# Query and key weights by column halves, tokens from another queue, and a new order of the first conversions

### What does this kernel compute?

```python
x = x + attn0(layernorm(x), w_qkv, b_qkv, w_out, b_out)
def attn0(hidden_states, w_qkv, b_qkv, w_out, b_out):
    qkv = hidden_states @ w_qkv + b_qkv            # 512 -> 3 x 512, 16 heads of 32
    q, k, v = jnp.split(qkv.reshape(B, S, NH, 3 * HD).transpose(0, 2, 1, 3), 3, axis=-1)
    scores = jnp.einsum('bhqd,bhkd->bhqk', q, k) / np.sqrt(HD)
    scores = jnp.where(causal, scores, -10000.0)
    ctx = jnp.einsum('bhqk,bhkd->bhqd', jax.nn.softmax(scores, axis=-1), v)
    return ctx.transpose(0, 2, 1, 3).reshape(B, S, H) @ w_out + b_out
```

### What was edited?

Query and key weights are laid out in HBM and SBUF so that a half of a load is a half of the output columns (all 512 rows). `P` then waits for half `g // 2` alone. The tokens are loaded by ScalarE's DMA queue and not by SyncE's. The order of SyncE's loads changes: first halves of query and key, then the query/key bias, then the second halves; the value bias goes behind load 3, context and output bias behind load 4, the transposed context and gate weights behind load 5. Each bias has a semaphore of its own. ScalarE takes the turned tokens ahead of all conversions and converts loads 2 and 3 later; VectorE takes the lower part of L010 in place of L001, and GpSimd takes L001.

```diff
         "ACT": """
-L000 L010 L011 T0 T1 L020 L001 L021 P10 P00 P11 P01 Z000 L030 L031 c0 Z101 Z110 Z111 P12 P02 R00 Z020 L041 P03
+T0 T1 L000 L010 L001 P10 P00 L011 P11 P01 Z000 L020 L021 Z101 Z110 Z111 P12 P02 R00 Z020 L030 L031 c0 L041 P03
 L040 Z021 R01 Z120 L050 B000 B001 R10 B010 R11 B011 B100 R20 Z030 B101 B110 B111 Z031 P13 C0 Z130 B200 B201 R21
...
         "DVE": """
-N T0 T1 L000 L001 P10 P00 P11 P01 Z001 Z010 Z100 L030 S00 S01 P12 P02 Z011 L031 L051 S10 P03 V1 S11 Z121 L060
+N T0 T1 L000 L010 P10 P00 P11 P01 Z001 Z010 Z100 S00 S01 P12 P02 Z011 L030 L031 L051 S10 P03 V1 S11 Z121 L060
 S20 V0 L070 L061 L071 Q0 S21 P13 C0 Q1 S30 S31 L081 Q2 C1 C2 Q3 C3 L091
...
         "Pool": """
-I M N0 L010 L011 K L020 L021 B0 C0 C1 N1 L120 L121 L130 L131 N2 S N3 L140 L141 L150 L151 L160 L161 B1 N4 N5 L170
+I M N0 K L001 L011 L020 L021 C0 B0 C1 N1 L120 L121 L130 L131 N2 S N3 L140 L141 L150 L151 L160 L161 B1 N4 N5 L170
...
+        self.qk_hi, self.qk_lo = (self.wreg[:, k * n:k * n + n // 2]
+                                  .rearrange("p (w a c n) -> p w a c n", w=2, a=2, c=KC) for k in range(2))
...
-    for i in range(NT):
-        sp.dma_start(m.x[:, i, :], xr[i]).then_inc(s.x_in[i], 16)
-    for n in range(SLOTS):
-        load(n)
-    sp.dma_start(m.bias_qk[:, :, :], dram["attn_bqk"]).then_inc(s.bias_in, 16)
-    sp.dma_start(m.bias_v[:, :, :], dram["attn_bv"].partition_broadcast(P)).then_inc(s.bias_in, 16)
-    sp.dma_start(m.bias_o[:, :, :], dram["attn_bo"].partition_broadcast(P)).then_inc(s.bias_in, 16)
+    for part in range(2):
+        for n in range(2):
+            load_part(n, part)
+        if part == 0:
+            sp.dma_start(m.bias_qk[:, :, :], dram["attn_bqk"]).then_inc(s.bias_qk_in, 16)
+    load(2)
+    load(3)
+    sp.dma_start(m.bias_v[:, :, :], dram["attn_bv"].partition_broadcast(P)).then_inc(s.bias_v_in, 16)
+    load(4)
     sp.dma_start(m.context, dram["ctx"].rearrange("(i p) d -> p i d", p=P)).then_inc(s.context_in, 16)
-    load(3)
+    sp.dma_start(m.bias_o[:, :, :], dram["attn_bo"].partition_broadcast(P)).then_inc(s.bias_o_in, 16)
+    load(5)
     sp.dma_start(m.ct[:, :, :], dram["ctx_t"]).then_inc(s.context_t_in, 16)
     sp.dma_start(m.gate_w[:, :, :], dram["gate_w"]).then_inc(s.gate_w_in, 16)
-    for n in range(4, ATTN_LOAD[1]):
+    for n in range(6, ATTN_LOAD[1]):
         load(n)
...
-            cols = slice(g * P, (g + 1) * P)
+            part, cols = g // 2, slice(g % 2 * P, (g % 2 + 1) * P)
+            if g % 2 == 0:
+
+                pe.wait_ge(*converted(s, a.weights + w, part))
             for c in range(KC):
-                if g == 0 and c % (KC // 2) == 0:
-
-                    pe.wait_ge(*converted(s, a.weights + w, c // (KC // 2)))
...
+def load_scalar(act, m, s, dram):
+
+    xr = dram["x"].rearrange("(i p) d -> i p d", p=P)
+    for i in range(NT):
+        act.dma_start(m.x[:, i, :], xr[i]).then_inc(s.x_in[i], 16)
...
-            act.wait_ge(s.bias_in, 48)
+            act.wait_ge(s.bias_qk_in, 16)
```

More of the change, by code:

```diff
@@ L289, in __init__ @@
         self.x_in = [sem(f"x_in{i}") for i in range(NT)]
-        self.bias_in = sem("bias_in")
+        self.bias_qk_in = sem("bias_qk_in")
+        self.bias_v_in = sem("bias_v_in")
+        self.bias_o_in = sem("bias_o_in")
         self.context_in = sem("context_in")
@@ L467, in load_sync, with load_part, load @@
 def load_sync(sp, m, s, dram, out):
-    xr = dram["x"].rearrange("(i p) d -> i p d", p=P)
-    def load(n):
+    def load_part(n, part):
         name, at, w = LOADS[n]
         source = dram[name][at[0], at[1]] if name == "attn_w" else dram[name][at]
-        for part in range(2):
[L476 to L481, removed]
+        if n >= SLOTS and w == LOADS[n - SLOTS][2]:
+            sp.wait_ge(*converted(s, n - SLOTS, part))
+        elif n >= SLOTS and part == 0:
+            wait_converted(sp, s, n - SLOTS)
+        half = slice(part * w // 2, (part + 1) * w // 2)
+        sp.dma_start(m.stage[:, n % SLOTS, half], source[:, half]).then_inc(s.w_in[n % SLOTS][part], 16)
+    def load(n):
+        for part in range(2):
+            load_part(n, part)
     def stack_context():
@@ L689, in fill @@
                     wait_fill(t)
-            cols = slice(g * P, (g + 1) * P)
+            part, cols = g // 2, slice(g % 2 * P, (g % 2 + 1) * P)
+            if g % 2 == 0:
+                pe.wait_ge(*converted(s, a.weights + w, part))
             for c in range(KC):
-                if g == 0 and c % (KC // 2) == 0:
-                    pe.wait_ge(*converted(s, a.weights + w, c // (KC // 2)))
-                for n, (stat, mov) in enumerate(three(m.w_hi[:, w, c, cols], m.w_lo[:, w, c, cols], m.yt_hi[:, c, :],
-                                                      m.yt_lo[:, c, :])):
+                for n, (stat, mov) in enumerate(three(m.qk_hi[:, w, part, c, cols], m.qk_lo[:, w, part, c, cols],
+                                                      m.yt_hi[:, c, :], m.yt_lo[:, c, :])):
                     ins = nc.tensor.matmul(bank[:, 0:S], stat, mov, start=(c == 0 and n == 0),
@@ L877, in fill @@
             v.wait_ge(s.f_full, f.full)
+            if layer == 0:
+                v.wait_ge(s.bias_v_in, 16)
             nc.vector.tensor_tensor(a.vals[:, at[0], :], bank[:, :], m.bias_v[:, layer, :], ALU.add)\
@@ L948, in bias_pool @@
     if layer == 0:
-        pool.wait_ge(s.bias_in, 48)
+        pool.wait_ge(s.bias_o_in, 16)
     pool.wait_ge(*y_tile_ready(s, norm, NT - 1))
@@ L1709, in _ @@
             def _(act):
+                load_scalar(act, m, s, dram)
                 attention_scalar(act, nc, m, s, 0)
@@ L1748, in kinds @@
     def kinds(w):
-        return np.stack([rows(w[:, k * H:(k + 1) * H]).reshape(P, KC * H) for k in range(4)])
+        whole = [rows(w[:, k * H:(k + 1) * H]) for k in range(4)]
+        halves = [x.reshape(P, KC, 2, H // 2).transpose(0, 2, 1, 3) if k < 2 else x for k, x in enumerate(whole)]
+        return np.stack([x.reshape(P, KC * H) for x in halves])
     def by_kind(w):
```

### Where does the old version spend its time?

One profiled execution on the slowest core, in us unless ns is written; L12 is line 12 of the kernel. 1 busy time (PEld: TensorE's weight loads), 2 busy tenths in 40 slices (PEclk: granted clock), 3 DMA queues, 4 the chain that ended last, 5 costly groups with the idle time before them and its releaser, 6 DMA issues.

```text
span 374.5 us, 6661 instructions; the slowest of 8 cores (368.7 to 374.5 us)
## 1 busy us (share of the span) xinstructions
PE 320.7 (86%) x2664; PEld 214.6 (57%) x2680; DVE 243.4 (65%) x436; ACT 191.0 (51%) x292; POOL 88.1 (24%) x74
## 2 busy tenths in 40 slices
PE   2098898879696959999899898937999999999996
PEld 2067566453584546766455222435967767876783
DVE  3157779867569664758658989593248496663563
ACT  1554677749157651445727877320445727535330
POOL 6492001017910089100000000094000000016500
PEclk9999999999899887999999999985999999999999
DMA  6989899786500009500000000026503655870001
GB/s 139 310 226 303 263 309 348 234 227 236 193 0 2 1 5 315 195 2 2 3 0 2 0 3 0 2 84 186 238 0 109 209 147 212 262 246 0 2 0 56
DMA packets 10846, 47.46 MB, mean 127 GB/s; under 512 B 1584, under 2 KB 1584, under 8 KB 10816
## 3 DMA queue, kind: packets, MB, share of 16 engines
q1 hardware_dynamic: 10816, 47.04, 39.6%
HBM read 45.64 MB, written 0.52 MB: 123 GB/s over the span
## 4 chain that ended last, share of the span: by engine, by line
PE 62%; DVE 18%; DMA 9%; ACT 7%; issue 2%; POOL 1%; SPq 1%; ACTq 0%; DVEq 0%
PE bank L1526 20%; PE bank L1539 9%; DMA sb_stage<-attn_w 6%; PE bank L697 4%; PE bank L1324 4%; PE bank L671 4%; DMA sb_stage<-mlp_w 3%; PE bank L775 3%; DVE sb_y L592 2%; PE bank L1136 2%; PE bank L788 2%; PE bank L611 2%; PE bank L1319 2%; PE bank L1124 2%; DVE sb_rowmax L1400 1%
## 5 line engine op out<-in xcount | busy, mean ns | idle before, releaser
L464 POOL TENSOR_TENSOR sb_wreg<-sb_stage,sb_wreg 128x1024 bf16<-128x1024 f32 (+1 forms) x16 | 38.1, 2395 | 95.4 <-ACT sb_wreg L442 95.4
L1526 PE MATMUL bank<-sb_yhi_reg,sb_freg 128*128 128x256 bf16 x256 | 47.3, 282 | 6.6 <-DVE sb_ylo_reg L1604 6.6
L442 ACT CAST sb_wreg<-sb_stage 128x1024 bf16<-128x1024 f32 (+1 forms) x28 | 33.4, 1230 | 22.4 <-DMA sb_stage<-attn_w 13.2
L599 POOL TENSOR_TENSOR sb_rstd<-sb_var,sb_neghalf 128x1 f32<-128x1 f32 x12 | 8.2, 679 | 131.5 <-DVE sb_var L589 131.4
L1526 PE MATMUL bank<-sb_ylo_reg,sb_freg 128*128 128x256 bf16 x128 | 36.1, 282 | 0.0
L697 PE MATMUL bank<-sb_yhi_reg,sb_wreg 128*128 128x256 bf16 x128 | 26.9, 304 | 9.7 <-DVE sb_ylo_reg L867 9.6
L1526 PE MATMUL bank<-sb_yhi_reg,sb_wreg 128*128 128x256 bf16 x192 | 33.8, 273 | 0.0
L1526 PEld LDWEIGHTS bank<-sb_yhi_reg,sb_freg 128*128 128x128 bf16 x256 | 25.9, 101 | 11.1 <-DVE sb_ylo_reg L1604 6.8
L1574 ACT ACTIVATE sb_work<-bank 128x256 f32<-128x256 f32 x28 | 10.6, 381 | 31.3 <-PE bank L1526 31.3
L1526 PE MATMUL bank<-sb_ylo_reg,sb_wreg 128*128 128x256 bf16 x96 | 26.2, 273 | 0.0
L611 PEld LDWEIGHTS bank<-sb_ident 128*128 128x128 bf16 x384 | 23.1, 101 | 2.2 <-issue 1.4
(11 more groups left out here) (186 smaller groups left out, 723.8 us busy)
## 6 DMA issues: line engine op xcount, KB each, us to landing
sb_stage<-moe_w SPq DMA_DIRECT2D x28, 768.0 KB, 6.3
sb_stage<-mlp_w SPq DMA_DIRECT2D x16, 768.0 KB, 11.7
sb_stage<-attn_w SPq DMA_DIRECT2D x16, 512.0 KB, 8.7
sb_x<-x SPq DMA_DIRECT2D x2, 256.0 KB, 3.1
sb_bias_v<-attn_bv SPq DMA_DIRECT2D x1, 512.0 KB, 12.4
sb_bias_o<-attn_bo SPq DMA_DIRECT2D x1, 512.0 KB, 13.6
sb_selreg<-ctx SPq DMA_DIRECT2D x1, 512.0 KB, 14.1
sb_ct<-ctx_t SPq DMA_DIRECT2D x1, 512.0 KB, 9.8
```

The costliest lines, as they stand in the source:

```text
L442: nc.scalar.copy(there[0], whole).then_inc(s.hi[n], 1)
L464: nc.gpsimd.tensor_tensor(there[1], whole, there[0], ALU.subtract).then_inc(s.lo[n % SLOTS][part], 1)
L1526: ins = nc.tensor.matmul(bank[t % 2][:, 0:S], w[which][:, c, :], y[:, c, :], start=(c == 0 and k == 0), stop=(c == KC - 1 and k == 2))
```

### How fast was the old version?

| | before |
|---|---|
| time, median of 3 | 375.51 us (375.35 to 376.54) |
| profiled execution: its own time | 377.21 us |
| its span (first to last instruction, slowest core) | 374.5 us |
| spans of the cores | 368.7 to 374.5 us |
| busy share of the span: TensorE, VectorE, ScalarE, GpSimd | 86%, 65%, 51%, 24% |
| HBM read | 45.64 MB |
| TensorE's granted clock, mean, by die | 0.962 and 0.963 |

### What did the forecast say?

Arrival and conversion of weights were taken to pace the first attention stage until about 54 us. A gain of 4.8 us, less about 0.8 us at the walls, left 4.0 us: 371.5 us predicted, range 369.3 to 374.1 us.

### Faster or slower?

The kernel now needs 2.6% more time.

| | before | after |
|---|---|---|
| time, median | 376.02 us (375.35 to 377.56) | 386.00 us (385.42 to 386.98) |
| ratio to before, 95% interval | 1 | 1.0263 (1.0224 to 1.0301) |
| profiled execution: slowest core's span | 374.5 us | 384.2 us |
| means over the 8 cores of the profiled execution, us: | | |
| first projection (`P10`) on TensorE | 17.7 | 21.9 |

The change costs 10 us. The means show where: 4.2 us at the first projection, 9.3 at load 5, 10.3 at the first normalisation, and from there the distance stays until the feed-forward (10.5 us); the spans end 9.5 us apart. Nothing after 107 us takes part.

What follows compares the result with a forecast made beforehand.

Steps and rivals of the forecast that it cites:

- The tokens leave PSUM at 8 to 10 us, and a second queue saves up to 0.9 us: First attention stage: ScalarE takes turned tokens before any weight half, not after three; tokens from a second queue save up to 0.9 us.
- The first projection starts at about 13.9 us: TensorE's first projection needs only L000 and L010, 1.5 MB with tokens instead of 2.5 MB; starts 4.8 us earlier than 18.71 us.
- The walls cost 0.8 us of the 4.8 gained, since the weight stream comes earlier: VectorE's fixed-order waits for loads 5 and 7 (40.78, 53.66 us); at 300 GB/s the stream gives 3.6 us back.
- part of it is lost: Slots free earlier, but load 5 waits for GpSimd's last conversion of L001, L011, L020, L021, near 28 us, losing part.
- The strongest way to the other side: GpSimd's 2.1 us conversions delay loads 4 and 5 by 3 us beyond regain; VectorE's wall at 55 us, 377.0 us; slower 0.05.
- From 54 to 100 us nothing changes: After the first attention stage the chain of waits holds no DMA from 54 to 100 us, so the gain should survive.

### Why was the prediction wrong?

Forecast were 371.5 us and a gain of 4.0; measured were 386.0 us and a loss of 10.

- **The tokens leave PSUM at 8 to 10 us, and a second queue saves up to 0.9 us.** This is the step that failed, and the main cause of the outcome. The tokens left PSUM at 14.75 and 17.31 us. On ScalarE's queue, beside weights on SyncE's, they needed 6.9 and 10.7 us to land instead of 3.1. With the tokens put back on SyncE's queue alone the kernel took 380.4 us: 5.6 of the 10 us. With the weights held until the tokens had landed, the first tile was ready at 3.63 us on that same queue, so it is the sharing and not the queue. The Trainium skill, "DMA: Bandwidth & Descriptors", section "Issuing engines are not separate DMA queues", says that DMAs from different issuing engines run on the same 16 DMA engines and interleave. The traces agree with it: on ScalarE's queue the tokens took a median of 3.0 us with SyncE's queue empty, and 6.9 and 10.7 us beside the weights.
- **A second delay of the tokens was not in the sum.** VectorE's normalisation of the second tile took 2.18 us, where the first tile took 0.54, beside a GpSimd memset that the change moved there. In the changed kernel it lies on the chain between the tokens and ScalarE's first conversion, so some 1.6 us of the 17.31 may be its share; no run took it away by itself. It also stands in the kernel with the tokens back, and there the chain goes through the second weight half, which landed only at 12.4 us.
- **Why late tokens were so dear.** In the kernel before, tokens on ScalarE's queue cost nothing (374.8 against 376.0 us, ratio 0.9966), because ScalarE converted three weight halves first. In the changed kernel ScalarE's first conversion slid from 9.8 to 17.8 us behind the tokens. With it slid the lower parts of the value weights, which free the staging slot of load 5, a feed-forward load: it was issued at 34.7 us and not at 25.4, and VectorE, which waits for it in a fixed place of its list, took it at a mean of 49.4 us and not 40.1. The queue alone cost nothing, the other edits alone 4.4 us, and both together 10. The slot of load 5 is not the whole way, though: with its conversions early and the load issued 4.0 us sooner, the time fell by only 1.8 us.
- **The first projection starts at about 13.9 us.** With the tokens in time it did nearly so: 14.7 us, 3.0 us ahead of the kernel before. The mechanism was right, and the arrival of the second weight half (12.4 us, forecast near 11.5) was a little off. It was worth nothing at the end, as the next point shows.
- **The walls cost 0.8 us of the 4.8 gained, since the weight stream comes earlier.** This fell too. Even with the tokens back, VectorE took load 5 at a mean of 41.8 us, 1.7 us later than before, since GpSimd freed its slot at about 28.5 us (25.3 before). That time was forecast ("near 28 us"), but what it does to the wall was waved off as "part of it is lost". The stream did not help: it was to move 300 GB/s from 19 us on, and moved 143 and then 256 in the changed kernel, and 238 and then 304 with the tokens back. VectorE's fixed list then passes the wall on to everyone. Moving the conversion of load 5 behind two score maxima brought 380.4 down to 377.6 us. Putting the biases and the context back in the old order did not help (380.0 us).
- **TensorE's clock was not in the sum.** An early start against a fixed wall makes a pause. In the kernel with the tokens back TensorE stood for 7.26 us, and the granted clock from 42 to 54 us was 0.72 (a mean of 0.71 over the cores, and 0.95 before the change), so part of the stretch ran at 1.2 GHz and not 2.4. With the pause filled by matmuls of no use and VectorE's wait kept, the clock was 1.00 on the slowest core and the time 378.0 us instead of 380.4.
- **The strongest way to the other side** was named as GpSimd's late conversions, which delay the loads by 3 us, with 377.0 us. The delay was there: with the tokens back, load 5 was issued 3.1 us later than before on the slowest cores. But converting the same halves early brought 386.0 only to 384.2 us, and with the tokens back it brought nothing (381.0 against 380.4 us), since ScalarE then waits for those halves itself. The loss of 10 us came mostly by another way.
- **From 54 to 100 us nothing changes.** This held: the distance was 10.3 us at the first normalisation and 10.5 us ahead of the feed-forward.

What stays open: the last 1.6 to 2.0 us that the two best variants are above the kernel before (ratios 1.0044 and 1.0053) were not taken apart; their first normalisation came only 0.4 and 0.6 us later than before. Removing the wait and the clock loss together was not tried. That the two overlap is likely, since a shorter pause also loses less clock, but it was not shown. Nor was the changed kernel run with ScalarE's old list, or without the memset beside the normalisation.

### What carries over to other kernels?

Where an engine's list begins with data from a small transfer, let that transfer have the DMA engines first: issue it ahead of the large ones or hold those back; a second queue gave no priority here. Before counting an earlier start as gain, find the next fixed wait on the arrival of data and ask whether it moves. If it does not, the gain turns into a pause, and TensorE may come out of the pause at the lower of its clocks. When a conversion frees a staging slot, moving the conversion also moves the load that comes into that slot next.

### What did the runs show of the hardware?

- 0.5 MB of tokens on a second queue took 6.9 and 10.7 us to land beside 512 KB weight loads on the first, and 3.1 us (median) ahead of them on the first; the second tile suffered more than the first.
- After a pause of 7.26 us TensorE ran slower: the four matmuls behind it (`Z021`, placing heads) took 1.09 us, and 0.64 us behind 6.20 us of filling.
- A normalisation step of VectorE (128x512 float32) took 2.18 us, where the one just ahead of it took 0.54, when it began 0.1 us before a GpSimd memset of 1.80 us in SBUF; it ended 0.3 us after the memset. All 8 cores show it, in the changed kernel and in that with the tokens back. The change moved this memset there, and no run took it away by itself. The Trainium skill, "SBUF — State Buffer", section "Who interferes with whom", names such a lock between a VectorE instruction in a 2-port mode and GpSimd. The 2.18 us agree with a step that is held for the whole memset. The page gives the ports to whoever issues first, and here the one that was held is the one that the trace has starting first, so the recorded starts do not show the order.
